# Column sums of Wq in a bank of their own, with the first transposes straight behind them

### Which function is being tuned?

```python
def _layernorm(x, axis=-1, eps=1e-05):
    m = jnp.mean(x, axis=axis, keepdims=True)
    v = jnp.var(x, axis=axis, keepdims=True)
    return (x - m) / jnp.sqrt(v + eps)
...
        q = (x @ Wq).reshape(B, L, H, d)
        feat = jax.nn.elu(q) + 1.0
...
    x = x + _L0_attn_ref(_layernorm(x, axis=-1), L0_attn_Wq, ...)
```

### Which lines change?

The column sums go to bank `qp[2]`, and `centre_wq` reads them there. The turns of even units no longer wait for `wq_split`. The seven `keep_warm` products behind the sums are gone; the seven ahead of them stay. The order of every list stays.

```diff
             def centre_wq():
                 dve.wait_ge(wq_sum, 1)
-                dve.scalar_tensor_tensor(out=wq_raw[:, :, :], in0=misc[0][:, 0:C].unsqueeze(1).to_broadcast([P, 2, C]), scalar=-1.0 / C,
+                dve.scalar_tensor_tensor(out=wq_raw[:, :, :], in0=qp[2][:, 0, :].unsqueeze(1).to_broadcast([P, 2, C]), scalar=-1.0 / C,
                                          in1=wq_raw[:, :, :], op0=ALU.mult, op1=ALU.add).then_inc(wq_split, 1)
...
                 if u == 0:
                     pe.wait_ge(consts, 16)
-                if u % 2 == 0:
-                    pe.wait_ge(wq_split, 1)
                 pe.wait_ge(rows_in(u), 16)
...
             keep_warm(7)
             pe.wait_ge(wq_in, 16)
             for half in range(2):
-                last = pe.matmul(misc[0][:, 0:C], ones[:, :], wq_raw[:, half, :], start=(half == 0), stop=(half == 1))
+                last = pe.matmul(qp[2][:, 0, :], ones[:, :], wq_raw[:, half, :], start=(half == 0), stop=(half == 1))
             last.then_inc(wq_sum, 1)
-            keep_warm(7)
```

### Where does the old version spend its time?

One profiled execution on the slowest core, in us unless ns is written; L12 is line 12 of the kernel. 1 busy time (PEld: TensorE's weight loads), 2 busy tenths in 40 slices (PEclk: granted clock), 3 DMA queues, 4 the chain that ended last, 5 costly groups with the idle time before them and its releaser, 6 DMA issues.

```text
span 293.1 us, 7361 instructions; the slowest of 8 cores (292.2 to 293.1 us)
## 1 busy us (share of the span) xinstructions
PE 278.8 (95%) x1938; PEld 263.0 (90%) x1938; DVE 227.5 (78%) x619; ACT 122.1 (42%) x282; POOL 169.7 (58%) x334
## 2 busy tenths in 40 slices
PE   8899999899999999999999999999999999999992
PEld 7799769899999999998998999999999887699871
DVE  1787668899896787897786886788887697886664
ACT  2466865733325315405215205204131586664341
POOL 2468987789878768845845844545211108570173
PEclk9999999999999999999999999999999999999998
DMA  7997021000000000000000000000000000010111
GB/s 132 311 343 226 9 68 78 0 3 2 0 3 2 1 2 1 2 1 0 3 0 4 0 0 3 2 1 1 2 0 3 1 0 2 1 38 1 38 37 37
DMA packets 4440, 9.98 MB, mean 34 GB/s; under 512 B 688, under 2 KB 1840, under 8 KB 4272
## 3 DMA queue, kind: packets, MB, share of 16 engines
q1 hardware_dynamic: 4400, 9.52, 10.7%
HBM read 8.47 MB, written 1.05 MB: 32 GB/s over the span
## 4 chain that ended last, share of the span: by engine, by line
PE 76%; DVE 11%; issue 7%; POOL 3%; ACT 1%; DVEq 1%; POOLq 0%; ACTq 0%
PE b_X L108 32%; PE b_F L108 14%; PE c_S L108 5%; PE a_qp L108 4%; DVE x L1857 2%; PE c_T L1890 2%; PE c_Y L108 2%; PE a_kvp L615 2%; PE a_qp L657 2%; PE b_X L1513 2%; DVE c_cmax L1821 2%; PE b_X L1515 1%; PE b_X L1514 1%; POOL x L1766 1%; PE a_misc L650 1%
## 5 line engine op out<-in xcount | busy, mean ns | idle before, releaser
L108 PE MATMUL b_X<-w_lo,b_h2T_hi 128*128 128x384 f32 x224 | 71.4, 319 | 0.0
L108 PE MATMUL b_X<-w_hi,b_h2T_hi 128*128 128x384 f32 x224 | 69.1, 309 | 0.0
L108 PE MATMUL b_X<-w_hi,b_h2T_lo 128*128 128x384 f32 x224 | 68.9, 308 | 0.0
L1399 DVE SCALAR_TENSOR_TENSOR b_acc<-b_X,b_mask,b_acc 128x384 f32<-128x384 f32 x112 | 59.2, 546 | 10.4 <-PE b_X L108 8.0
L108 PEld LDWEIGHTS b_X<-w_lo,b_h2T_hi 128*128 128x128 f32 x224 | 42.1, 188 | 1.2 <-issue 0.8
L108 PEld LDWEIGHTS b_X<-w_hi,b_h2T_hi 128*128 128x128 f32 x224 | 42.2, 188 | 0.2
L108 PEld LDWEIGHTS b_X<-w_hi,b_h2T_lo 128*128 128x128 f32 x224 | 42.1, 188 | 0.0
L1766 POOL TENSOR_TENSOR x<-x,c_term 128x256 f32<-128x256 f32 x24 | 17.7, 737 | 21.9 <-ACT c_term L1806 19.1
L1193 ACT ACTIVATE b_expo<-b_gated 128x16 f32<-128x16 f32 x8 | 1.7, 218 | 45.9 <-DVE b_gated L1378 45.9
L1036 POOL TENSOR_TENSOR b_rstd<-b_ve,minus_half 128x2 f32<-128x2 f32 x24 | 17.6, 735 | 3.6
L1034 POOL TENSOR_SCALAR b_ve<-b_mv 128x2 f32<-128x2 f32 x24 | 5.4, 224 | 21.2 <-DVE b_mv L1283 20.1
(11 more groups left out here) (295 smaller groups left out, 873.5 us busy)
## 6 DMA issues: line engine op xcount, KB each, us to landing
raw_early<-Wkvq SPq DMA_DIRECT2D x4, 384.0 KB, 13.0
w_raw<-Wkvq SPq DMA_DIRECT2D x4, 384.0 KB, 16.3
x<-x_in SPq DMA_DIRECT2D x4, 256.0 KB, 5.0
x<-x_in SPq DMA_DIRECT2D x2, 512.0 KB, 7.8
wo_raw<-Wo SPq DMA_DIRECT2D x1, 1024.0 KB, 6.1
out<-x SPq DMA_DIRECT2D x4, 256.0 KB, 2.5
wo_raw<-W SPq DMA_DIRECT2D x1, 512.0 KB, 8.9
a_w_raw<-W SPq DMA_DIRECT2D x1, 512.0 KB, 9.5
```

Source lines behind the costliest of these rows:

```text
L108: last = eng.matmul(out, a, b, start=(begin and i == 0), stop=(end and i == n - 1))
L1399: dve.scalar_tensor_tensor(out=acc[:, b % 2, i, 0:w], in0=expert_bank(k)[:, 0:w], scalar=mask[:, b % 2, i, e:e + 1], in1=acc[:, b % 2, i, ...
```

### How long did it take before?

| what | value |
|---|---|
| time, median of 3 (lowest to highest) | 294.74 us (294.62 to 294.79) |
| the profiled execution's own time | 294.69 us |
| its span on the slowest core | 293.1 us |
| mean granted TensorE clock by core | 0.995 to 0.999 |
| PE / DVE / POOL / ACT busy share | 95% / 78% / 58% / 42% |

### What happened to the run time?

The edit hardly moved the run time (+0.47%).

The changed kernel takes 296.09 us (median of 5, 295.39 to 296.85) against 294.74 us (294.43 to 294.81): the ratio is 1.0047, 95% interval 1.0034 to 1.0061. It is slower by 0.47%, outside the predicted range of 293.8 to 294.9 us.

What follows compares the result with a forecast made beforehand. The slowest core bounds the time, through a chain of waits on TensorE to 32 us. Gains of 0.9 us on two cores leave 0.1 on the maximum, 0.1 to 0.6 in other executions: 294.45 us, range 293.8 to 294.9.

Steps and rivals of the forecast that it cites:

- The early start: First projection on core 3: it starts at about 9.8 us instead of 10.72, a gain of 0.9 us.
- Rows that come late: Core 4 waits for its rows from memory, gains about nothing and becomes the slowest; 0.1 us gained on the maximum.
- The clock: TensorE ahead of the first projection, core 3: upper level at about 7.4 us, then idle some 1.7 us instead of 1.36.
- strongest rival: The longer gap costs one core the upper level; first two projections take twice as long, 296.5 us; slower 0.11.

### Why was the prediction wrong?

**The main cause.** The seven products of ones behind the column sums were what kept TensorE's clock up through the idle time at the start. Without them several of the eight cores fall from 2.4 to 1.2 GHz for about 3.4 us, in the first projections. From the first projection to the end the four cores that fell took 283.8 to 284.0 us, the four others 282.4 to 282.5: 1.3 to 1.6 us for a fall. As the slowest core is the time, one fall among eight is enough. Taking out nothing but these products, with the old bank and the old wait, gave 296.20 us, ratio 1.0058 to the kernel before; putting them back into the changed kernel gave 294.68, ratio 0.9995. Moved into the idle time ahead of the projection, they gave a profiled execution of 293.85 us in which no core fell.

**The early start: right.** The prediction said that on core 3 the projection would start at 9.8 us instead of 10.72, because the low weights on VectorE end at 8.84 whatever TensorE does. They did end at 8.84, and the projection started at 9.69.

**Rows that come late: only in part.** The prediction had core 4, at 293.0 us before, gain about nothing, because it waits for its rows, and so become the slowest; that left 0.1 us of gain in the profiled execution. This step missed too. After the change core 4 started its projection 0.53 us earlier, at 9.38, and had the shortest span of all, 291.8 us. Before the change it had taken 283.1 us from the first projection to the end, where the seven others took 282.3 to 282.5, so that 0.6 us of its long span came after its projection had begun and had nothing to do with its rows. Where the clock held, the gain was larger than forecast: with the products moved behind the turns (TensorE's transposes of the rows), the five executions without a slow core took 293.85 to 294.34 us, 0.4 to 0.9 below the kernel before, where the prediction had 0.1 to 0.6. Late rows did limit core 6, which waited 1.51 us for them and started its projection at 10.40 us, 0.32 us ahead of the slowest of before. The fall then made it 1.2 us slower than that: 0.32 us less for the start, 1.13 us more for twelve products (2.80 against 1.67), 0.42 us more for the turns (1.29 against 0.87).

**The clock: the step that failed.** The prediction compared one gap ahead of the projection with another on one core, 1.7 us against 1.36. It named the loss of the clock as its strongest rival, but gave a slower kernel 11 chances in 100 and left the loss out of its sum. Four things were wrong in it.

- The gap was taken too short. On core 3 the turns were done at 7.67 us, not 8, and the gap was 2.02 us, not 1.7; over the cores it was 1.1 to 2.3 us.
- The wait for the rows ahead of the turns was left out. The products had stood over that as well; after the change cores 0, 1, 2, 4 and 6 were idle there for another 0.31 to 1.51 us.
- The risk was weighed for one core, though any of the eight can lose. In five executions of the changed kernel 19 of 40 spans were 293.4 us or more, and none of the five had fewer than two such cores. In 19 executions of the kernel before it was 2 of 152.
- The price of a fall was taken too high: 2.8 us (two projections of 1.4 us twice as long), where the four falls of the profiled execution cost 1.3 to 1.6. That the rival's 296.5 us lies close to the measured 296.09 is therefore in part luck. In the profiled execution four cores fell, and the slowest was one that had also waited for its rows. Falls that last twice as long exist, too: with only the products taken out one core stayed at 1.2 GHz for 6.8 us and took 285.2 us from the first projection to the end.

Neither the longest gap nor the sum of the idle time decides. Core 7 kept its clock over 2.33 us in one piece and core 4 over pieces of 1.42 and 1.07; cores 1 and 6 lost it with pieces of 0.53 and 1.47, and of 1.51 and 1.13 us, core 3 with one piece of 2.02. The cores also differ in the moment at which the clock first comes up (the passes of the column sums took 1.03 us on core 4 and 1.91 on core 3), and what decides between them is left open here. The Trainium skill (page "TensorE: Matmul & The Clock Gate", section "A second HAM failure mode: psum-queue depth-cycling") tells of a kernel in which TensorE idled briefly between groups of products, often enough to make its clock go down and up again. Here the pauses were one or two per core, and the clock of four of eight cores went down and up, with no idle time between the sums and the projection longer than 2.33 us. The traces thus agree that no long pause is needed; they don't show pauses that come often.

**What stands and what is open.** With the products moved behind the turns the profiled execution took 293.85 us, and five of ten were at 294.34 or below; the other five, at 295.59 or above, had one or two cores at 294.0 us or more. The mean clocks say that five of these six cores fell: 0.989 to 0.991, against 0.994 to 1.0 in the 75 other spans. That they fell in the wait for the rows is supported by two runs. With the rows made later as well, seven of eight cores ran slow, but in waits of 2.07 to 3.29 us, longer than the 0.80 to 1.15 us in question. With four products in that wait, the time was 0.19% below the kernel before, interval 0.10% to 0.29%. There is no trace of one of the five long executions, so this part is argued and not shown.

### What carries over to other kernels?

Work that nothing reads can still be doing something: before products of ones are taken out, list every idle stretch of TensorE that they cover, waits for loads included, on every core and not only on the profiled slowest. When each of eight cores can lose 1.5 us by chance and the slowest counts, a gain of at most 0.9 us is not worth a risk of about one in two for each. Where filler stands in the way of real work and is moved, look at every idle stretch that is left, ahead of the freed work and behind it: with only the one behind it filled, five of ten executions still lost.

### What did the runs show of the hardware?

- Two cores of one execution of the same program differed by 1.55 us between two marks of the start (first and second projection) by the granted clock alone: 0.50 from about 10.5 to 13.9 us on core 6, 1.00 on core 7.
- The clock can fall when the idle time is already over. On core 3 of the changed kernel TensorE was idle for 2.02 us up to 9.69 us, worked at the pace of one product every 0.12 us, and went to one every 0.21 us only at about 10.5 us.
- When the clock has not come up yet, the profile's granted clock doesn't show it: in the run with only the products taken out core 5 reads 1.00 from 8 to 16 us, though its turns took 1.94 us and not 1.04. The pace of the products is the surer sign.
- In the profiled executions with both idle times filled and with the rows made later, all eight cores went to a granted clock of 0.81, in neither of the two levels: with both filled, cores 4 to 7 for about 15 us in one piece (core 4, about 25 to 41 us), cores 0 to 3 in shorter pieces. The Trainium skill (page "TensorE: Matmul & The Clock Gate", section "Seeing it yourself") tells of a peak-current limit at 13/16 of the clock, which is 0.8125, that sets in when three or more cores of a die run dense products and lasts as long as they do. The 0.81 agrees; that a limit of current was at work is not shown here. On core 0 the clock was back at 1.00 from 29.4 to 36.5 us, between two stretches of 0.81, while TensorE was busy for all of the 7.10 us, so by its busy time the limit did not last as long as the load there.
